# Folding A's second and third blocks in three fp32r passes from split Wk and Wq

### What is the reference?

```python
qn  = layer_norm(x, g_q, be_q);  kvn = layer_norm(ctx, g_kv, be_kv)
q   = qn @ Wq.T + bq             # Wq 512 x 512
k   = kvn @ Wk.T + bk            # Wk 512 x 384
v   = kvn @ Wv.T + bv
out = x + (softmax(q @ k.T) @ v) @ Wd.T + bd
```

### Which lines change?

The second and third blocks (`e` 1 and 2) of Wq and of the scaled, centred Wk are split. ACT writes the rounded part of centred Wk in place of the fp32 one, and casts Wq; DVE subtracts for Wk's remainder and splits the extra column; POOL subtracts for Wq's remainder. PE adds hi*hi, hi*lo and lo*hi into the same banks. The first and last blocks stay fp32. All folds take 386 columns, the last of which is zero. POOL's second rstd of x moves ahead of a sum, and DVE's `dot_v` behind the normalisation of x.

```diff
@@ -116,6 +116,8 @@
             x = sb("x", [P, TILES, QD], on=early)
             xt_hi, xt_lo = (sb(n, [P, QC, XE], F32R, on=early) for n in ("xt_hi", "xt_lo"))
             a_hi, a_lo = (sb(n, [P, QC, KD], F32R, on=early) for n in ("a_hi", "a_lo"))
+            wk_hi, wk_lo = (sb(n, [P, EC, WK], F32R, on=early) for n in ("wk_hi", "wk_lo"))
+            wq_hi, wq_lo = (sb(n, [P, EC, QD], F32R, on=early) for n in ("wq_hi", "wq_lo"))
         wvd_hi = sb("wvd_hi", [P, EC, KD + E], F32R)
         with ExitStack() as once:
             wvd = sb("wvd", [P, EC, KD + E], on=once)
@@ -165,6 +167,11 @@
         k_neg_ready = sem("k_neg_ready")
         ck_ready = sem("ck_ready")
         wkc_ready = sem("wkc_ready")
+        zero_ready = sem("zero_ready")
+        wq_hi_ready = sem("wq_hi_ready")
+        wq_split = sem("wq_split")
+        ck_hi_ready = sem("ck_hi_ready")
+        wk_split = sem("wk_split")
         a_filled = sem("a_filled")
         a_hi_ready = sem("a_hi_ready")
         a_split = sem("a_split")
@@ -307,15 +314,28 @@
                     last.then_inc(k_rows_filled, 1)
 
             def fold_a(e, qc):
-                into = ps[:, A_BANK0 + qc, 0:KD + 1]
+                into = ps[:, A_BANK0 + qc, 0:WK]
                 at = KD + qc * P
                 start, stop = e == 0, e == EC - 1
                 pe.wait_ge(wkq_loaded[e], 16)
                 pe.wait_ge(wkc_ready, e + 1)
                 pe.wait_ge(ck_ready, e + 1)
-                last = nc.tensor.matmul(into, wkq[:, e, at:at + P], wkc[:, e, 0:KD + 1], start=start, stop=stop)
+                pe.wait_ge(zero_ready, 1)
+                last = nc.tensor.matmul(into, wkq[:, e, at:at + P], wkc[:, e, :], start=start, stop=stop)
                 if stop:
                     last.then_inc(a_filled, 1)
+
+            def fold_split_a(e, qc):
+                into = ps[:, A_BANK0 + qc, 0:WK]
+                cols = slice(qc * P, (qc + 1) * P)
+                pe.wait_ge(wq_hi_ready, e)
+                pe.wait_ge(wkc_ready, e + 1)
+                pe.wait_ge(ck_hi_ready, 2 * e)
+                nc.tensor.matmul(into, wq_hi[:, e, cols], wk_hi[:, e, :], start=False, stop=False)
+                pe.wait_ge(wk_split, 2 * e)
+                nc.tensor.matmul(into, wq_hi[:, e, cols], wk_lo[:, e, :], start=False, stop=False)
+                pe.wait_ge(wq_split, e)
+                nc.tensor.matmul(into, wq_lo[:, e, cols], wk_hi[:, e, :], start=False, stop=False)
 
             def turn_x(qc):
                 if qc == 0:
@@ -469,9 +489,11 @@
                 nc.tensor.transpose(ps[:, 4 + i % 2, 0:P], ident[:], ident[:])
             turn_vecs()
             spread_k_rows()
-            for e in range(EC - 1):
+            for qc in range(QC):
+                fold_a(0, qc)
+            for e in range(1, EC - 1):
                 for qc in range(QC):
-                    fold_a(e, qc)
+                    fold_split_a(e, qc)
             fold_a(EC - 1, 0)
             fold_a(EC - 1, 1)
             for qc in range(QC):
@@ -522,9 +544,14 @@
         @block.scalar
         def _(act):
             def centre_wk(e):
+                into = wk_hi if 0 < e < EC - 1 else wkc
                 act.wait_ge(k_neg_ready, e + 1)
-                nc.scalar.activation(wkc[:, e, 0:KD], wkg[:, e, 0:KD], ACT.Identity,
+                nc.scalar.activation(into[:, e, 0:KD], wkg[:, e, 0:KD], ACT.Identity,
                                      bias=k_neg[:, e:e + 1]).then_inc(wkc_ready, 1)
+
+            def hi_wq(e):
+                act.wait_ge(wkq_loaded[e], 16)
+                nc.scalar.copy(wq_hi[:, e, :], wkq[:, e, KD:]).then_inc(wq_hi_ready, 1)
 
             def normalise_x(t):
                 act.wait_ge(x_shift_ready, t // NT + 1)
@@ -591,11 +618,14 @@
                 nc.scalar.activation(c_hi[:, k, b * N:(b + 1) * N], cw[:, b, k, :], ACT.Identity,
                                      bias=vec("be_kv")[:, k:k + 1]).then_inc(c_hi_ready, 1)
 
-            for e in range(EC - 1):
-                centre_wk(e)
+            centre_wk(0)
+            hi_wq(1)
+            centre_wk(1)
+            hi_wq(2)
+            centre_wk(2)
             for t in range(NT):
                 normalise_x(t)
-            centre_wk(EC - 1)
+            centre_wk(3)
             hi_rt(0, 0)
             hi_a(0)
             hi_xt(0)
@@ -672,6 +702,19 @@
                                                scalar=vec("bk")[:, e:e + 1], op0=ALU.mult, op1=ALU.add,
                                                accum_out=wkc[:, e, KD:KD + 1]).then_inc(ck_ready, 1)
 
+            def hi_ck(e):
+                dve.wait_ge(ck_ready, e + 1)
+                dve.wait_ge(zero_ready, 1)
+                nc.vector.tensor_copy(wk_hi[:, e, KD:WK], wkc[:, e, KD:WK]).then_inc(ck_hi_ready, 2)
+
+            def lo_wk(e):
+                dve.wait_ge(ck_hi_ready, 2 * e)
+                nc.vector.tensor_tensor(wk_lo[:, e, KD:WK], wkc[:, e, KD:WK], wk_hi[:, e, KD:WK].bitcast(F32),
+                                        ALU.subtract).then_inc(wk_split, 1)
+                dve.wait_ge(wkc_ready, e + 1)
+                nc.vector.scalar_tensor_tensor(wk_lo[:, e, 0:KD], wkg[:, e, 0:KD], k_neg[:, e:e + 1],
+                                               wk_hi[:, e, 0:KD].bitcast(F32), ALU.add, ALU.subtract).then_inc(wk_split, 1)
+
             def negate_k(e):
                 dve.wait_ge(k_sum_ready, e + 1)
                 nc.vector.tensor_scalar(k_neg[:, e:e + 1], k_sum[:, e:e + 1], -1.0 / KD, None, ALU.mult).then_inc(k_neg_ready, 1)
@@ -831,6 +874,7 @@
                 nc.vector.scalar_tensor_tensor(x_cols[:, f, cols], h_place(b, f), c2[:, f:f + 1], x_cols[:, f, cols], ALU.add,
                                                ALU.add).then_inc(out_ready, 1)
 
+            nc.vector.memset(wkc[:, :, KD + 1:WK], 0.0).then_inc(zero_ready, 1)
             dve.wait_ge(vecs_turned, 1)
             nc.vector.tensor_copy(vecs[:], ps[:, VEC_BANK, 0:NV]).then_inc(vecs_ready, 1)
             dve.wait_ge(vecs_ready, 1)
@@ -840,21 +884,25 @@
             scale_wk(1)
             negate_k(1)
             dot_ck(1)
+            hi_ck(1)
+            lo_wk(1)
             x_stats_of(0)
             x_stats_of(1)
             x_variance(0)
             scale_wk(2)
             negate_k(2)
             dot_ck(2)
+            hi_ck(2)
+            lo_wk(2)
             x_stats_of(2)
             x_stats_of(3)
             x_variance(1)
             scale_wk(3)
             negate_k(3)
             dot_ck(3)
-            dot_v()
             for t in range(NT, TILES):
                 normalise_x(t)
+            dot_v()
             lo_a(0)
             lo_xt(0)
             lo_xt(1)
@@ -951,6 +999,11 @@
                 nc.gpsimd.tensor_tensor(xt_lo[:, :, NB:XE], cols, xt_hi[:, :, NB:XE].bitcast(F32),
                                         ALU.subtract).then_inc(xt_pad_split, 1)
 
+            def lo_wq(e):
+                pool.wait_ge(wq_hi_ready, e)
+                nc.gpsimd.tensor_tensor(wq_lo[:, e, :], wkq[:, e, KD:], wq_hi[:, e, :].bitcast(F32),
+                                        ALU.subtract).then_inc(wq_split, 1)
+
             def rstd_x(b):
                 tiles = slice(b * NT, (b + 1) * NT)
                 pool.wait_ge(x_mv_done, NT * (b + 1))
@@ -1002,13 +1055,15 @@
             pool.wait_ge(const_ready, 2)
             pad_xt()
             part_ca(0)
+            lo_wq(1)
             part_ca(1)
             add_ca(1)
             rstd_x(0)
             shift_x(0)
+            lo_wq(2)
             part_ca(2)
+            rstd_x(1)
             add_ca(2)
-            rstd_x(1)
             lo_rt(0, 0)
             part_ca(3)
             add_ca(3)
```

### What did one profiled run look like?

One profiled execution on the slowest core, in us unless ns is written; L12 is line 12 of the kernel. 1 busy time (PEld: TensorE's weight loads), 2 busy tenths in 40 slices (PEclk: granted clock), 3 DMA queues, 4 the chain that ended last, 5 costly groups with the idle time before them and its releaser, 6 DMA issues.

```text
span 86.5 us, 1343 instructions; the slowest of 8 cores (83.1 to 86.5 us)
## 1 busy us (share of the span) xinstructions
PE 79.5 (92%) x455; PEld 70.2 (81%) x455; DVE 57.2 (66%) x158; ACT 42.6 (49%) x73; POOL 44.9 (52%) x57
## 2 busy tenths in 40 slices
PE   2852999999999999999999999999999999999970
PEld 2632555557699999999999888889999999999960
DVE  0009499772889988846636989735887649995440
ACT  5003227604999027999701999991892043430000
POOL 4003748894389998499999993499200000000000
PEclk9999568888888888888888888888888888888888
DMA  0899999998994029998861000000000000004431
GB/s 6 221 163 356 306 310 282 337 342 295 319 364 195 12 38 333 295 279 304 341 259 42 0 4 0 0 0 0 0 0 8 0 0 0 0 0 139 134 102 61
DMA packets 4223, 12.64 MB, mean 146 GB/s; under 512 B 477, under 2 KB 1527, under 8 KB 3831
## 3 DMA queue, kind: packets, MB, share of 16 engines
q1 hardware_dynamic: 4215, 12.54, 46.2%
HBM read 11.62 MB, written 0.92 MB: 145 GB/s over the span
## 4 chain that ended last, share of the span: by engine, by line
PE 88%; DMA 6%; DVE 1%; ACT 1%; SPq 1%; issue 0%; DVEq 0%
PE ps L316 16%; PE ps L415 11%; PE ps L294 9%; PE ps L293 9%; PE ps L292 9%; DMA wkq<-in_wkq 6%; PE ps L450 6%; PE ps L452 6%; PE ps L451 6%; PE ps L339 3%; PE ps L340 3%; PE ps L342 3%; PE ps L326 2%; PE ps L423 1%; PE ps L353 1%; ACT wkc L526 1%
## 5 line engine op out<-in xcount | busy, mean ns | idle before, releaser
L316 PE MATMUL ps<-wkc,wkq 128*128 128x385 f32 x32 | 14.2, 612 | 2.5 <-ACT wkc L526 2.5
L316 PEld LDWEIGHTS ps<-wkc,wkq 128*128 128x128 f32 x32 | 7.5, 239 | 8.3 <-issue 8.0
L987 POOL TENSOR_TENSOR z_lo<-z,z_hi 125x384 fp32r<-125x384 f32 x12 | 11.7, 1025 | 2.5 <-ACT z_hi L559 2.5
L982 POOL TENSOR_TENSOR rt_lo<-raw_t,rt_hi 128x750 fp32r<-128x750 f32 x6 | 10.9, 1838 | 3.0 <-ACT rt_hi L544 3.0
L450 PE MATMUL ps<-pt_hi,z_hi 125*128 125x224 f32 x36 | 11.3, 313 | 0.0
L292 PE MATMUL ps<-g_hi,rt_hi 128*125 128x224 f32 x36 | 11.0, 305 | 0.0
L452 PE MATMUL ps<-pt_hi,z_lo 125*128 125x224 f32 x36 | 11.0, 305 | 0.0
L451 PE MATMUL ps<-pt_lo,z_hi 125*128 125x224 f32 x36 | 11.0, 305 | 0.0
L293 PE MATMUL ps<-g_lo,rt_hi 128*125 128x224 f32 x36 | 10.9, 302 | 0.0
L294 PE MATMUL ps<-g_hi,rt_lo 128*125 128x224 f32 x36 | 10.8, 301 | 0.0
L993 POOL TENSOR_TENSOR wvd_lo<-wvd,wvd_hi 128x512 fp32r<-128x512 f32 (+1 forms) x8 | 8.9, 1154 | 1.4 <-ACT wvd_hi L563 1.4
(11 more groups left out here) (112 smaller groups left out, 194.2 us busy)
## 6 DMA issues: line engine op xcount, KB each, us to landing
z<-in_ctx SPq DMA_DIRECT2D x2, 1152.0 KB, 17.8
raw_t<-in_ctx_cols SPq DMA_DIRECT2D x6, 375.0 KB, 14.4
wkq<-in_wkq SPq DMA_DIRECT2D x4, 448.0 KB, 7.3
wvd<-in_wvd SPq DMA_DIRECT2D x4, 448.0 KB, 7.0
x<-in_x SPq DMA_DIRECT2D x2, 512.0 KB, 9.0
wd_rows<-in_wd_rows SPq DMA_DIRECT2D x1, 1024.0 KB, 12.8
x_cols<-in_x_cols SPq DMA_DIRECT2D x1, 896.0 KB, 13.2
out<-x_cols SPq DMA_DIRECT2D x8, 112.0 KB, 1.8
```

Source lines behind the costliest of these rows:

```text
L316: last = nc.tensor.matmul(into, wkq[:, e, at:at + P], wkc[:, e, 0:KD + 1], start=start, stop=stop)
L982: nc.gpsimd.tensor_tensor(rt_lo[b][:, k, :], raw_t[b][:, k, :], rt_hi[b][:, k, :].bitcast(F32), ALU.subtract).then_inc(rt_split, 1)
L987: nc.gpsimd.tensor_tensor(z_lo[b][0:MK, j, :], z[b][0:MK, j, :], z_hi[b][0:MK, j, :].bitcast(F32), ALU.subtract).then_inc(z_split[b], 1)
```

### What were the times without the change?

| | |
|---|---|
| time, median of 2 runs | 88.14 us (87.97 to 88.31) |
| the profiled execution's own time | 88.26 us |
| its span, slowest core (core 0) | 86.5 us; all cores 83.1 to 86.5 us |
| busy in that span | PE 79.5, DVE 57.2, POOL 44.9, ACT 42.6 us |
| granted clock of TensorE, mean | core 0 0.819, the others 0.840 to 0.852 |
| chain that ended last | PE 88%, DMA 6% |
| PE's waits in the fold | 2.5 us, for the first centred block |

### What was expected?

The prediction took PE to be bound by the fold of A up to 20.4 us. Splitting two blocks saves 1.55 us, less 0.35 us of waits, net 1.2 us, giving 86.9 us, range 86.2 to 87.8.

### Did it help?

Faster: a run takes 8.0% less time than it did.

The changed kernel takes 80.84 us (median of 11 runs, 80.63 to 81.96), the kernel before 88.04 us (10 runs, 87.35 to 88.56). The ratio is 0.9204, 95% interval 0.9162 to 0.9246: 8% faster, far outside the range that was forecast.

What follows compares the result with a forecast made beforehand.

Steps and rivals of the forecast that it cites:

- a gain over 2%: Whole kernel: chance 0.12 of faster by over 2%; within 2% 0.83, slower by over 2% 0.05.
- the clock behind the fold: Granted clock: 0.5 soon after the fold starts, 0.8 from about 12.4 us; fold matmuls and split passes priced at 0.8.
- The gain of the fold itself: Fold of A, second and third blocks: 1.55 us saved on PE, less 0.35 us of waits, net 1.2 us.
- The price of a split pass: Fold on PE: 386 columns need about 0.20 us, twelve passes 2.4 us a block, against 3.16 us in fp32.
- the waits: PE at the third block's parts and at the normalised x: together 0.2 to 0.4 us lost.
- GpSimd's subtraction: Third block: starts after the shift of x at 13.6 us, ends near 14.9 us; PE wants it at about 14.8 us.
- The normalisation on DVE: Ahead of the turning of x: 2.46 us long, ending at 19.0 to 19.1 us; PE would want x at 18.9 us.
- The forecast's way to a slower kernel: GpSimd's subtractions run much longer beside DVE; third block and rstd of x 2 us late, PE idles: 88.6 us.
- GpSimd's subtractions: Added work on GpSimd: two 512-column subtractions, estimated at 1.3 us each from a 384-column one of 1.00 us.
- the chain is PE's: From 8.07 us almost to the end the waits stay on PE; its saving counts fully if operands are in time.

### Why was the prediction wrong?

The prediction had 86.9 us (86.2 to 87.8) and 12% for a gain over 2%; measured were 80.84 us.

**The step that failed: the clock behind the fold was taken to stay at 0.8.** The prediction read that level off the page, priced the passes at it and carried it over to the changed kernel, without a reason and without a rival in which it changes. It is an event instead. In the profile of the kernel before, all eight cores fall from full speed (or, on core 0, from half speed) to 0.81 at 12 to 18 us, while they run fp32 folds, and stay there to the end. In the profile of the changed kernel none does, and from 20 us on all eight run their matmuls at full speed. That is the main cause of the measured outcome: on the slowest cores it took 66.1 us from the turning of x to the end before, and 57.8 us after. Two neighbouring split passes of 224 columns start 0.13 us apart before and 0.11 us apart after (both on core 4).

What shows the cause:
- On one chip the kernel before was seen in both conditions. At full clock it took 78.72 to 80.09 us (8 executions, median 79.6), with a fallen pair of cores 86.20 to 87.25 us (7 executions, median 87.0). Code and chip are the same, so the clock alone is worth about 7.4 us.
- The change makes the fall rare. On a second chip the kernel before fell in 11 of 11 executions, 29 of 44 pairs of cores, and the changed kernel beside it in 1 of 6, 1 of 24 pairs. In the 12 executions behind its measured time the changed kernel never fell; the kernel before took 87.35 us or more in all 10 of its own, which it was seen to take only with a fallen pair.
- What PE runs in the second and third block carries it. With these blocks in fp32 again, PE's waits for the split parts gone, three unused fp32 folds ahead of the turning of x, and all work of the change on the other engines and its 386 columns left in, the clock fell in 8 of 8 executions, 13 of 32 pairs, and the kernel took 89.52 us; the kernel before beside it fell in 11 of 11, 25 of 44 pairs. That was on a third chip, on which the changed kernel was not run. It undoes the kind of matmul and the pauses of PE together, and which of the two keeps the clock up is not shown.
- The Trainium skill, "TensorE: Matmul & The Clock Gate", section "Seeing it yourself", describes a current limit that takes a die to 13/16 of the clock under dense matmuls on several cores and holds it while the load lasts. The level (0.81) and the holding agree with the traces here. It advises to budget that level for dense matmuls on all cores, by which the changed kernel would have taken about 89 us (an estimate: 80.84 plus the 8.3 us by which the stretch behind the fold differs); the trace differs, with the mean of every core at 0.971 or more. It has the whole die fall; here pairs of cores (0 and 1, 2 and 3, and so on) fell, in one execution two cores at 0.847 beside six at 0.997 or more.

**The gain of the fold itself was forecast at 1.2 us and is a loss.** The price of a split pass fits: forecast were 0.20 us at 0.8 of the clock, measured 0.18 us at full clock, where one of the two matmuls of an fp32 fold takes 0.32 us. The terms that were mis-sized are the waits: forecast 0.2 to 0.4 us together, measured on core 4 as 0.40 us for Wk's remainder (at the weight load), 0.85 us for Wq's and 1.63 us ahead of the turning of x. GpSimd's subtraction ended at 16.16 us, not 14.9 us, and the normalisation of x at 21.1 us, not 19.1 us, because the extra DVE work pushed the statistics of x and so the shift behind which GpSimd's subtraction stands: it began at 14.89 us, not 13.6 us. The normalisation on DVE began at 17.97 us, where it was 16.46 us, and took 3.13 us, forecast 2.46 us; why it took longer is not shown. Over the cores PE turns x at 20.1 to 21.2 us where it was 17.0 to 20.4 us. At full clock the changed kernel takes 80.42 to 81.96 us and the kernel before 78.72 to 80.09 us: the change by itself costs about 1 us, though these are from different chips.

Cores 0 and 3 also ran the fold at half speed from about 15.4 to 19 us, behind their waits; the forecast had no term for that, and it was not on the slowest core.

**The forecast's way to a slower kernel**, late parts and a late x, did happen: against the forecast the third block's part came 1.3 us late and x 2.0 us, on core 4. The reason was not the one given, as GpSimd's subtractions took 1.27 and 1.28 us, with 1.3 us forecast. At equal clock it would have decided the sign.

**What was right:** that the chain is PE's (88% of it in the kernel before) and a microsecond of PE there is a microsecond of the span. With 32 more fp32 matmuls ahead of the turning of x, 10.4 us long, of which some 1.6 us fill PE's wait, the changed kernel got 8.8 us slower at full clock. The forecast applied it to the fold only, while the clock applied it to the 60 us behind.

**What stays open.** Not every fp32 stretch brings the fall: 32 fp32 matmuls in a row at 19 to 30 us of the changed kernel left the clock up in 5 of 6 executions, and the sixth fell earlier, by its means of 0.825 and 0.828. Even with 3.4 us at half speed counted in, as cores 0 and 3 of the changed kernel have them, they put the fall at about 16 to 18 us, ahead of the extra matmuls (an estimate: 3.4 us at 0.50, the rest up to the fall at 1.00 and behind it at 0.81, over 99.8 and 99.1 us). Why only the stretch at 12 to 18 us does it was not found.

Whether the split passes or PE's pauses keep the clock up isn't settled. For the pauses: in the profile of the kernel with fp32 back and the waits gone, the pair that fell is the only one without a wait of PE at 12 to 14 us, and in each of the other three pairs one core waited, for 0.20, 1.50 and 1.53 us. Against them: in the kernel before, PE waited on cores 1 and 2 for 0.59 and 0.25 us, up to 12.6 and 12.2 us, and their clock fell all the same, at about 12.5 and 12.9 us; and in the changed kernel with its pauses filled, by split passes or by fp32 folds, no pair of 8 fell in either. That was in two executions each, and fp32 with the change's waits did not fall either, in two, all on a chip where the kernel before kept 51 of 60 pairs up.

### What carries over to other kernels?

When a page shows the granted clock at 0.8, look at where it falls and what PE runs there, and in other executions and on other cores whether it always does: a level that is held to the end can hang on a few microseconds at the start, and was worth more here than the local saving that was sought. Judge a change to that stretch by two numbers, the time at equal clock and the share of executions that fall. Here the change costs about 1 us at equal clock and gained about 8 us by the clock.

### What did the runs show of the hardware?

**Falls come in pairs of cores and differ by chip.** In none of 95 executions of all kernels did one core of a pair fall alone. The kernel before fell in 9 of 60 pairs on one chip, and in 29 and 25 of 44 on two others. No mean of a fallen core of the kernel before was above 0.855: over a span of 85 us, 0.855 x 85 = 72.7 against 0.81 x 85 = 68.9, and 3.8 / 0.19 = 20 us at full clock at most. So, unless it also had a stretch at half speed, no core fell later than 20 us, by when the fold is all but done (an estimate).

**A granted clock of 1.00 in the first microseconds need not be real.** The changed kernel's weight loads of fp32 folds on core 4, and the window that holds them:

```profile
9.45 0.34 PEld L324 LDWEIGHTS ps<-wkc,wkq 128*128 128x128 f32 x1 [0.31 <-issue]
...
10.10 0.33 PEld L324 LDWEIGHTS ps<-wkc,wkq 128*128 128x128 f32 x1 [0.31 <-issue]
```

```profile
8.00:10.00 2.00, 1.97 (x3) 1.17 (x4) 1.61 (x6) 1.24 (x2) 1.04 (x2) 1.00 1.03 320
```

They are 0.65 us apart, the pace of half speed (1.2 GHz), under a granted clock of 1.00: core 0 of the kernel before has 0.64 us between its loads in a stretch that the trace gives as 0.50, and 0.32 us is the full-speed pace of the same matmul. The spacing is the surer clock.

**Small DVE operations stretched beside GpSimd's subtraction.** The changed kernel, core 4: a copy of two columns takes 0.64 us while GpSimd subtracts, and 0.17 us later, when it doesn't. The slow copy ends at 10.28 us, the subtraction at 10.25 us.

```profile
8.97 1.28 POOL L1004 TENSOR_TENSOR wq_lo<-wkq,wq_hi 128x512 fp32r<-128x512 f32 x1 [0.96 <-ACT wq_hi L554]
...
9.64 0.64 DVE L708 CAST wk_hi<-wkc 128x2 fp32r<-128x2 f32 x1
...
13.98 0.17 DVE L708 CAST wk_hi<-wkc 128x2 fp32r<-128x2 f32 x1
```

Behind it DVE's 384-column subtraction takes 0.88 us against 0.61 us for the next block's. No run took GpSimd's work away, so the coincidence is seen and the cause not shown.
